# A message-passing kernel on one core: cycles of sixteen gathered groups and one picked group in place of eight and one

## The chip, the core and the metric

The kernel runs on one core of a Trainium2 chip. The metric is the device time of one execution in microseconds (us). A core has five engines that run their own instruction streams and meet through semaphores: TensorE (PE, matrix products), VectorE (DVE), ScalarE (ACT), GpSimd (POOL) and SyncE (SP, which here issues most of the transfers).

## What is computed

A graph layer over 12500 nodes and 400000 edges, sorted by destination:

```python
h = jnp.maximum(_layernorm(x, axis=-1), 0.0)            # 12500 x 48
tmp = jnp.concatenate([h[dst], h[src], edge_attr], 1)   # 400000 x (48 + 48 + 32)
m = jax.nn.relu(tmp @ W1 + b1) @ W2 + b2                # hidden 128, out 48
out = x + jax.ops.segment_sum(m, dst, num_segments=12500)
```

## The kernel before

**Start.** In seven chunks of fourteen tiles of nodes h is normalised and multiplied with the two halves of W1. The products go to two tables in HBM: a_table (for destinations, with b1) and b_table (for sources). h itself is also kept in SBUF as packed words (h_tab, 80 words per node, 99 blocks of 128 nodes, of which 98 hold nodes).

**Tiles and groups.** Edges are worked in tiles of 128. A group is four or three tiles (`STEP_TILES = (4, 3)`, alternating) whose destinations lie in a window of 48 nodes. For a group: z = onehot(dst) x rows of a_table + edge x W1 (one product per tile, `make_z`, L1286), plus the source's part; relu; sums over destinations (`make_sums`, L1294); for each pair of groups one product with W2 (`fold`, L1300) and an add into the output in SBUF (`add_out`, L1014).

**Three ways for the source's part.** Most groups are *gathered*: POOL issues one indirect DMA per tile, which fetches 128 rows of b_table (`gather_group`, L535), into one of four slots. The gather of group k waits for the copy of its indices (`take_idx`, L639, on ACT), which waits for the sums of group k-4, since these free the slot. Then DVE adds the gathered rows to z (`add_z`, L1001) and ACT applies relu (L655). Every eighth group is followed by a *picked* group of four tiles: no gather, the rows of h are picked out of h_tab by products with one-hot matrices. Per tile DVE makes nine 128x128 one-hot blocks (`key_hot`, L1025), PE makes two runs of nine accumulating products each, of 480 and of 400 columns (`run_p`, L1310), ACT copies the eleven parts with a mask (`pick`, L674), and DVE sums them (`sum_picked`, L1047) and, once per four tiles, unpacks the words. Then comes the picked group's *tail*: turn (L1320), z (L1333), relu, sums (L1341), fold (L1347), add (L1096). The first sixteen cycles also carry one *early* group each (64 tiles), whose rows were gathered straight from x during the start-up.

**Order.** All is written out by hand. There are CYCLES = 95 cycles; in cycle c each engine goes through the steps j = 0 to 7, one gathered group per step, k = 4 + 8c + j: PE makes z of k-1, sums of k-3, one run of the picked tiles (run j), and on even steps a fold. The runs of cycle c are picked in the same cycle, and their tail is worked off in cycle c+1 and its start in c+2. The last cycle has 8 + EXTRA = 12 groups and no picks. PE, ACT and DVE repeat a cycle's body in hardware loops, POOL loops over the gathers of a cycle. SP loads edges, destinations and rows of a_table for group k once z of group k-4 is made, and stores the front of the output when the last groups run.

Of the kernel before, what the change touches and what calls it, by code (L numbers as in the profile page):

```python
# [20 lines left out]
PERIOD = 8  # L21
BLOCKS = 9
RUN_PARTS = (6, 5)
PARTS = sum(RUN_PARTS)
# [16 lines left out]
CYCLES = 95  # L41
EXTRA = 4
EXTRA_TILES = EXTRA // 2 * TWO_STEPS
PAD_TILES = 3
COUNT_PIECES = 16
# [3 lines left out]
def gnn(nc, x_rows, x_main, x_last, x_t, src_t, src_p, dst_t, dst_n, edge_t, w1, b1, w2, b2, out_t):  # L49
# [36 lines left out]
    assert BLOCKS * PARTS >= node_tiles and RUN_PARTS[0] * words <= BANK and runs == PERIOD  # L86
    assert PERIOD == 2 * SLOTS and LEAD == SLOTS and early_tiles == EARLY_A + EARLY_B + EARLY_C
# [9 lines left out]
    with ctx:  # L97
# [30 lines left out]
        key_sb = sb("key_sb", [P, 3, p_cols])  # L128
# [212 lines left out]
        def _(sp):  # L341
# [14 lines left out]
            sp.dma_start(key_sb[:, 0, :].bitcast(I32), src_p).then_inc(src_in, 16)  # L356
# [23 lines left out]
            for c in range(chunks):  # L380
                if c == 2:
                    sp.wait_ge(base_ready, 1)
                    sp.dma_start(base_row, base_f[:]).then_inc(base_stored, 16)
                if c == 3:
                    sp.wait_ge(base_stored, 16)
                    sp.dma_start(base_bc, base_row.partition_broadcast(P)).then_inc(base_spread, 16)
                    sp.wait_ge(dst_float, 1)
                    sp.dma_start(dst_row, dst_nat).then_inc(dst_row_stored, 16)
                for k, (u0, u1) in enumerate(stores):
                    sp.wait_ge(ab_ready, c * units + u1)  # L390
                    j0, j1 = c * chunk_tiles + 2 * u0, c * chunk_tiles + 2 * u1
                    sp.dma_start(b_rows[:, j0:j1, :], ab_stage[:, c % 2, 2 * u0:2 * u1, 1, :]
                                 ).then_inc(b_stored[k][c % 2], 16)
                    sp.dma_start(a_rows[:, j0:j1, :], ab_stage[:, c % 2, 2 * u0:2 * u1, 0, :]
                                 ).then_inc(a_stored[k][c % 2], 16)
                if c == 5:
                    sp.dma_start(out_sb[:, win_at:bc_at], x_t[:, win_at:bc_at]).then_inc(xt_in, 16)
                    sp.wait_ge(key_step, 4)
                    sp.dma_start(key_row, key_sb[:, 2, :]).then_inc(key_stored, 16)
# [14 lines left out]
            def store_front(k):  # L414
                part = slice(k * front_piece, (k + 1) * front_piece)
                if k == 0:
                    sp.wait_ge(settled_ready, 1)
                    sp.wait_ge(out_added, fetched - late)
                    sp.wait_ge(p_out_added, place_p(items - 1, 0))
# [16 lines left out]
            def cycle(c, it, first=False, final=False, more=True):  # L436
                for j in range(PERIOD + EXTRA if final else PERIOD):
                    k = LEAD + c * PERIOD + j
                    if k >= SLOTS:
                        load_edges(k, it, False)  # L440
                        load_a(k, it)
                    if final and j >= 3 + EXTRA:
                        store_front(j - 3 - EXTRA)
                    if j == 0 and 0 < c <= EARLY:
                        load_tail(c - 1 + it, (c - 1 + it) * TILES, place_e(c - 1, it), c == 1)
                    if j == (4 if c <= EARLY else 0) and not first:
                        load_tail(p_group(c - 1, it), p_tile(c - 1, it), place_p(c - 1, it))
                    if j == PERIOD - 1 and more:
                        load_key(c + 1, it)
# [118 lines left out]
        def _(act):  # L568
# [130 lines left out]
            def cycle(c, it, first=False, final=False):  # L699
                for j in range(PERIOD + EXTRA if final else PERIOD):  # L700
# [20 lines left out]
                    if j == 4 and not first:  # L721
                        keep_tail_h(place_p(c - 1, it))
# [4 lines left out]
                    if c == 1 and j == 5:  # L727
                        act.wait_ge(early_ready, 4)
                    if j == 5 and c < EARLY:
                        keep_early(c, it)  # L730
                    if j == 6 and not first:
                        rectify_tail(place_p(c - 1, it))
# [20 lines left out]
            for k in range(fetched, fetched + 3):  # L753
                weigh_b2(k - 3, 0)
                rectify(k - 3, 0)
                if k % 2 == 0:
                    copy_sums(k - 3, 0)
                if k == fetched:
                    copy_sums_tail(place_p(items - 1, 0))
# [13 lines left out]
        def _(dve):  # L773
# [117 lines left out]
            def split_keys():  # L891
                dve.wait_ge(src_in, 32)
                src_f, part_f, key_f = key_sb[:, 0, :].bitcast(I32), key_sb[:, 1, :], key_sb[:, 2, :]
# [205 lines left out]
            def cycle(c, it, first=False, final=False, more=True):  # L1099
                for j in range(PERIOD + EXTRA if final else PERIOD):  # L1100
# [3 lines left out]
                    if j == 0 and not first:  # L1104
                        sum_picked(2, c - 1, it)
                    if j == 1 and not final:
                        key_hot(1, c, it)
# [3 lines left out]
                    if j == 3 and not first:  # L1111
                        dst_hot_t_tail(p_group(c - 1, it), place_p(c - 1, it))
                    if j == 3 and not final:
                        key_hot(2, c, it)
                    if j == 4 and not final:
                        sum_picked(0, c, it)
                    if j == 0 and 0 < c <= EARLY:
                        dst_hot_tail((c - 1 + it) * TILES, place_e(c - 1, it), c == 1)
                    if j == 4 and not first:
                        dst_hot_tail(p_tile(c - 1, it), place_p(c - 1, it))  # L1120
                    if j == 5 and not final:
                        key_hot(3, c, it)
                    if j == 6 and not final:
                        sum_picked(1, c, it)
                    if j == 7 and more:
                        key_hot(0, c + 1, it)
# [3 lines left out]
                    if j % 2:  # L1130
                        beside, after = None, None
                        if c > 1:
                            beside, after = {1: (place_p(c - 2, it), None), 3: (None, place_p(c - 2, it))}.get(j, (None, None))
# [11 lines left out]
                    if j == 7 and c < EARLY:  # L1145
# [7 lines left out]
                    if c in (EARLY, EARLY + 1):  # L1153
                        count_inside((c - EARLY) * PERIOD + j)
# [36 lines left out]
            for k in range(fetched, fetched + 3):  # L1191
                add_z(k - 3, 0)
                if k % 2:
                    add_out(k - 4, 0, None, place_p(items - 1, 0))
                    add_out_tail(p_group(items - 1, 0), place_p(items - 1, 0), 0, k - 4)
            add_out(fetched - 1, 0, place_p(items - 1, 0))
# [45 lines left out]
        def _(pe):  # L1242
# [61 lines left out]
            def run_p(r, c, it):  # L1304
                n, t, q = c + it, r // 2, r % 2
                if r >= 2 or c:
                    pe.wait_ge(p_picked, n * runs + r - 1)
                for i in range(BLOCKS):
# [5 lines left out]
                mm.then_inc(p_run_done, 1)  # L1314
# [41 lines left out]
            def cycle(c, it, first=False, final=False):  # L1356
                ends_e = 0 < c <= EARLY
                for j in range(PERIOD + EXTRA if final else PERIOD):
# [5 lines left out]
                    if j == 3 and not first:  # L1364
# [3 lines left out]
                    if j == 5 and not first:  # L1368
                        make_z_tail(place_p(c - 1, it))
                    if j == 7 and not first:  # L1370
                        make_sums_tail(place_p(c - 1, it))
                    if j == 7 and c < EARLY:
                        turn_e(c, it)
                    if not final:
                        run_p(j, c, it)
# [4 lines left out]
                    if j == 0 and c > 1:  # L1380
                        fold_tail(place_p(c - 2, it))
# [20 lines left out]
            for k in range(fetched, fetched + 3):  # L1402
# [5 lines left out]
                if k == fetched:  # L1408
                    fold_tail(place_p(items - 1, 0))
# [64 lines left out]
```

## Time and profile before

| | |
|---|---|
| median of 3 runs | 3469.36 us (3468.13 to 3474.51) |
| span of the profiled execution | 4774.3 us (its own time beside the span is not given apart) |
| mean granted PE clock in it | 0.850 of full speed |
| busy: PE / weight loads / POOL / DVE / ACT | 3927.4 / 3397.9 / 2613.2 / 2554.6 / 2043.4 us |
| indirect gathers | 2688, 948 ns each |
| DMA | 380.47 MB, 80 GB/s over the span |

How to read it: the profiled execution took over a third longer than the timed ones, so its durations of single instructions can be used, while its gaps, and the share that an engine was busy, have to be judged. "Idle before" names the wait of an engine and what ended it; "remote", or "another core or an unknown queue", is a wait that the profile can't put down to anything; "issue" one in which the engine waited for nobody.

### The profile page before, as it was taken

How to read it: one execution, taken by the hardware profiler on the slowest of the kernel's cores; microseconds unless marked ns; L12 is line 12 of the kernel's file. 1: busy time of each engine (PE TensorE's matmuls, PEld its weight loads, DVE VectorE, ACT ScalarE, POOL GpSimd, SP SyncE). 2: the span in 40 equal slices, each digit the busy share in tenths (PEclk: the TensorE clock that was granted, in tenths of full speed). 3: DMA queues.
4: the chain of work that ended last, by engine and by line, in shares of the span. 5: the costliest groups of instructions: out<-in, count | busy, mean ns of one | idle time of the engine just before them, and what ended most of it. 6: DMA issues, size and time to landing. Idle time of an engine off the chain costs nothing.

```text
span 4774.3 us, 95161 instructions
## 1 busy us (share of the span) xinstructions
PE 3927.4 (82%) x21992; PEld 3397.9 (71%) x21992; DVE 2554.6 (54%) x5906; ACT 2043.4 (43%) x7414; POOL 2613.2 (55%) x2766
## 2 busy tenths in 40 slices
PE   3788888888888888888888888888888888888887
PEld 3677777777777777777777777777777777777776
DVE  3655555565555555555555555555555555555553
ACT  2444444444444444444444444444444444444443
POOL 5455555555555555555555555555555555555555
PEclk9988888888888888888888888888888888888886
DMA  4522222222222222222222222222222222222223
GB/s 146 142 80 72 75 78 79 78 78 75 76 77 76 78 74 75 76 78 76 76 75 74 77 77 77 76 76 73 77 74 77 75 77 73 78 75 79 74 79 81
DMA packets 286658, 380.47 MB, mean 80 GB/s; under 512 B 90916, under 2 KB 190549, under 8 KB 285542
## 3 DMA queue, kind: packets, MB, share of 16 engines
q0 software_dynamic: 88064, 177.91, 14.7%
q1 hardware_dynamic: 198342, 201.58, 14.6%
q10 hardware_dynamic: 208, 0.49, 0.1%
q8 instruction: 16, 0.26, 0.0%
q14 instruction: 28, 0.23, 0.0%
HBM read 362.58 MB, written 17.04 MB: 80 GB/s over the span
## 4 chain that ended last, share of the span: by engine, by line
another core or an unknown queue 30%; issue 19%; DVE 18%; PE 14%; DVEq 11%; SPq 4%; ACT 4%; DMA 1%; ACTq 0%
PE ps L1310 6%; DVEq L1004 5%; DVE lhs L992 5%; PE ps L1286 3%; PE ps L1294 3%; DVE gath L1001 2%; DVE work L1047 2%; DVE onehot L979 2%; DVE p_hot L1025 2%; ACT work L674 2%; DVE nodes L1014 2%; SPq L411 1%; SPq L412 1%; DVEq L1093 1%
## 5 line engine op out<-in xcount | busy, mean ns | idle before, releaser
L535 POOL DMA_INDIRECT gath<-b_table,idx x2688 | 2549.3, 948 | 2127.3 <-ACT idx L639 1294.6
L1310 PE MATMUL ps<-h_tab,p_hot 128*128 128x480 f32 (+1 forms) x6768 | 1944.0, 431 | 259.5 <-issue 255.7
L1310 PEld LDWEIGHTS ps<-h_tab,p_hot 128*128 128x128 f32 x6768 | 1449.9, 226 | 467.6 <-issue 344.3
L674 ACT ACTIVATE work<-ps,work 128x80 f32<-128x80 f32 x4136 | 1039.1, 408 | 1675.3 <-remote 1458.2
L1286 PE MATMUL ps<-rhs,lhs 96*128 96x128 f32 x5376 | 906.6, 316 | 270.1 <-DVE gath L1001 124.3
L1286 PEld LDWEIGHTS ps<-rhs,lhs 96*128 96x128 f32 x5376 | 785.3, 219 | 403.1 <-issue 331.8
L1014 DVE TENSOR_TENSOR nodes<-ps,nodes 48x48 f32 x768 | 153.7, 200 | 1611.5 <-remote 1490.1
L1294 PE MATMUL ps<-onehot,gath 128*128 128x48 f32 x5376 | 799.6, 295 | 88.4 <-ACT gath L655 75.0
L1294 PEld LDWEIGHTS ps<-onehot,gath 128*128 128x128 f32 x5376 | 783.1, 221 | 109.1 <-ACT gath L655 95.0
L1025 DVE TENSOR_TENSOR p_hot<-work,ps 128x1152 fp32r<-128x1152 f32 x376 | 506.6, 1347 | 57.7 <-PE ps L1310 34.0
L992 DVE TENSOR_SCALAR_CACHE_REDUCE lhs<-nodes 48x512 f32<-48x512 f32 (+1 forms) x768 | 520.0, 677 | 32.0 <-issue 5.7
L655 ACT ACTIVATE gath<-gath 128x512 f32<-128x512 f32 (+1 forms) x768 | 441.2, 574 | 209.6 <-issue 118.9
L1001 DVE TENSOR_TENSOR gath<-ps,gath 128x512 f32<-128x512 f32 (+1 forms) x768 | 479.5, 624 | 53.4 <-issue 29.9
L1047 DVE TENSOR_REDUCE work<-work 128x80 f32<-128x880 f32 x376 | 398.1, 1059 | 0.0
L639 ACT COPY idx<-src_sb 128x4 int32 (+1 forms) x764 | 156.6, 205 | 515.1 <-remote 469.9
L979 DVE TENSOR_TENSOR onehot<-ps,dst_rel 128x192 f32<-128x192 f32 (+1 forms) x768 | 250.4, 326 | 123.3 <-remote 101.6
L648 ACT ACTIVATE b_deg<-b_bc,deg 48x48 f32<-48x48 f32 x768 | 258.2, 336 | 15.2
L1300 PEld LDWEIGHTS ps<-sums,w_sb 128*48 128x48 f32 x768 | 69.6, 134 | 228.9 <-issue 145.1
L1300 PE MATMUL ps<-sums,w_sb 128*48 128x96 f32 x768 | 155.7, 289 | 72.2 <-ACT sums L659 69.1
L659 ACT COPY sums<-ps 128x96 f32<-128x96 f32 x384 | 98.3, 256 | 199.6 <-issue 92.0
L1333 PE MATMUL ps<-rhs_p,work 128*128 128x128 f32 x880 | 140.4, 294 | 33.6 <-issue 33.3
L1341 PE MATMUL ps<-work 128*128 128x48 f32 x880 | 130.7, 290 | 18.3 <-issue 18.2
(128 smaller groups left out, 1640.8 us busy)
## 6 DMA issues: line engine op xcount, KB each, us to landing
nodes<-dst_row SPq DMA_DIRECT2D x494, 96.0 KB
gath<-b_table,idx POOLq DMA_INDIRECT x2688
nodes<-dst_row SPq DMA_DIRECT2D x384, 72.0 KB
lhs<-in_edge_t SPq DMA_DIRECT2D x384, 64.0 KB
work<-key_row SPq DMA_DIRECT2D x94, 256.0 KB
lhs<-in_edge_t SPq DMA_DIRECT2D x384, 48.0 KB
rhs<-a_table SPq DMA_DIRECT2D x768, 24.0 KB
work<-in_edge_t SPq DMA_DIRECT2D x220, 32.0 KB
```

Source lines behind the costliest of these rows:

```text
L535: pool.indirect_dma_start(gath[:, u, t, :], None, b_table, bass.IndirectOffsetOnAxis(ap=idx[:, u, t:t + 1], axis=0)).then_inc(gathered[u], 16)
L648: nc.scalar.activation(b2_deg[r:r + WIN, k // 2 % 2, :], b2_bc[0:WIN, :], ACT.Copy, scale=deg[:, u:u + 1]).then_inc(b2_ready, 1)
L655: nc.scalar.activation(z, z, ACT.Relu).then_inc(r_ready, 1)
L674: m = nc.scalar.activation(p_sel[:, t % 2, :, at_j], ps_run[:, q, j * words:(j + 1) * words], ACT.Copy, scale=p_mask[:, at_j, t:t + 1])
L979: nc.vector.tensor_tensor(onehot[:, u, 0:n, :], iota_ps.unsqueeze(1).to_broadcast([P, n, WIN]), dst_rel[:, ds(tile_of(k, it), n)].unsqueez ...
L992: nc.vector.tensor_scalar(lhs[0:WIN, u, 0:cols], dst_bc[:, u, 0:cols], first_node[:, ds(g, 1)], None, ALU.is_equal, ALU.add, accum_out=deg ...
L1001: nc.vector.tensor_tensor(z, ps_z[:, k % 2, 0:n * P], z, ALU.add).then_inc(z_added, 1)
L1025: nc.vector.tensor_tensor(p_hot[:, t % 2, :, :], p_key[:, t * P:(t + 1) * P].unsqueeze(1).to_broadcast([P, BLOCKS, P]), key_iota_ps.unsque ...
L1047: nc.vector.tensor_reduce(p_words[:, t, :], p_sel[:, t % 2, :, :], AX.X, ALU.add).then_inc(p_h_ready, 1)
L1286: mm = nc.tensor.matmul(ps_z[:, k % 2, t * P:(t + 1) * P], lhs[:, u, t * P:(t + 1) * P], rhs[:, u, :], start=True, stop=True)
L1294: mm = nc.tensor.matmul(ps_sum[:, k % 2 * WIN:(k % 2 + 1) * WIN], gath[:, u, t, :], onehot[:, u, t, :], start=(t == 0), stop=(t == step_ti ...
L1310: mm = nc.tensor.matmul(ps_run[:, q, 0:m * words].rearrange("p (j w) -> p j w", j=m), p_hot[:, t % 2, i, :], h_tab[:, first:first + BLOCKS ...
```

## The change

A cycle has sixteen gathered groups and one picked group in place of eight and one; there are 50 cycles in place of 95, and 32 groups in the last. Each of the eight runs is made as five and four products in two successive steps. The tail of a picked group is worked off wholly in the next cycle, at other steps, and so are the loads of keys and tails, the copies and the comparisons. The tiles of padding at the end go from 3 to 5.

```diff
-PERIOD = 8
+PERIOD = 16
+RUN_BLOCKS = (5, 4)
-CYCLES = 95
-EXTRA = 4
+CYCLES = 50
+EXTRA = 16
-PAD_TILES = 3
-COUNT_PIECES = 16
+PAD_TILES = 5
+COUNT_PIECES = PERIOD
...
# SP
-                    if final and j >= 3 + EXTRA:
-                        store_front(j - 3 - EXTRA)
+                    if final and 0 <= j - 7 - EXTRA < pieces:
+                        store_front(j - 7 - EXTRA)
-                    if j == (4 if c <= EARLY else 0) and not first:
+                    if j == (6 if c <= EARLY else 0) and not first:
                         load_tail(p_group(c - 1, it), p_tile(c - 1, it), place_p(c - 1, it))
-                    if j == PERIOD - 1 and more:
+                    if j == PERIOD - 2 and more:
                         load_key(c + 1, it)
...
# ACT
-                    if j == 0 and not first:
+                    if j == 1 and not first:
                         pick(runs - 1, c - 1, it)
-                    if j > 0 and not final:
-                        pick(j - 1, c, it)
+                    if j % 2 and 1 < j < PERIOD and not final:
+                        pick((j - 3) // 2, c, it)
-                    if j == 0 and c > 1:
-                        copy_sums_tail(place_p(c - 2, it))
+                    if j == 10 and not first:
+                        copy_sums_tail(place_p(c - 1, it))
-                    if j == 4 and not first:
+                    if j == 6 and not first:
                         keep_tail_h(place_p(c - 1, it))
...
# DVE
-                    if j == 2 and not first:
+                    if j == 4 and not first:
                         sum_picked(3, c - 1, it)
                         unpack_words(c - 1, it)
+                    if j in (3, 7, 11) and not final:
+                        key_hot((j + 1) // 4, c, it)
+                    if j in (6, 10, 14) and not final:
+                        sum_picked((j - 6) // 4, c, it)
-                    if j == 7 and more:
+                    if j == PERIOD - 1 and more:
                         key_hot(0, c + 1, it)
-                    if j == 1 and c > 1:
-                        add_out_tail(p_group(c - 2, it), place_p(c - 2, it), it, k - 4)
+                    if j == 11 and not first:
+                        add_out_tail(p_group(c - 1, it), place_p(c - 1, it), it, k - 4)
-                    if j == 0 and not final:
+                    if j == 2 and not final:
                         part_masks(c, it)
-                    if c in (EARLY, EARLY + 1):
-                        count_inside((c - EARLY) * PERIOD + j)
+                    if c == EARLY:
+                        count_inside(j)
...
# PE
-            def run_p(r, c, it):
+            def run_p(r, h, c, it):
                 n, t, q = c + it, r // 2, r % 2
-                if r >= 2 or c:
+                if h == 0 and (r >= 2 or c):
                     pe.wait_ge(p_picked, n * runs + r - 1)
-                for i in range(BLOCKS):
+                for i in range(RUN_BLOCKS[0] * h, RUN_BLOCKS[0] + RUN_BLOCKS[1] * h):
...
-                mm.then_inc(p_run_done, 1)
+                if h == 1:
+                    mm.then_inc(p_run_done, 1)
...
                     if not final:
-                        run_p(j, c, it)
+                        run_p(j // 2, j % 2, c, it)
-                    if j == 0 and c > 1:
-                        fold_tail(place_p(c - 2, it))
+                    if j == 10 and not first:
+                        fold_tail(place_p(c - 1, it))
```

## Rows read from the trace of the kernel before

**Rows 1.** Span and clock of the core; busy time of each engine (the page).
```profile
core 0: 4774.3 us, clock 0.850
...
PE 3927.4 (82%) x21992; PEld 3397.9 (71%) x21992; DVE 2554.6 (54%) x5906; ACT 2043.4 (43%) x7414; POOL 2613.2 (55%) x2766
```

**Rows 2.** Waits: engine, line, waited for, us in total, times, longest us.
```profile
DVE nodes L1014 <- remote: 1490.1, 307, 7.1
ACT work L674 <- remote: 1458.2, 279, 8.9
POOL gath L535 <- ACT idx L639: 1294.6, 388, 5.5
POOL gath L535 <- issue: 764.3, 2299, 2.9
```

**Rows 3.** Timelines of PE and DVE: start us, us, engine, line, idle before.
```profile
2043.94 0.33 PE L1301 MATMUL ps<-pair_ident,b_deg 112*48 112x96 f32 x2
...
2050.78 0.54 DVE L1014 TENSOR_TENSOR nodes<-ps,nodes 48x48 f32 x2 [5.92 <-remote]
```

**Rows 4.** Timeline of POOL, first and last of seven gathers.
```profile
2075.70 0.95 POOL L535 DMA_INDIRECT gath<-b_table,idx  x1 [2.84 <-ACT idx L639]
...
2083.27 0.95 POOL L535 DMA_INDIRECT gath<-b_table,idx  x1 [0.30 <-issue]
```

**Rows 5.** Timeline of PE, one pair of groups and more.
```profile
2082.64 0.37 PE L1300 MATMUL ps<-sums,w_sb 128*48 128x96 f32 x2
...
2084.92 0.60 PE L1320 MATMUL ps<-ident,p_h 128*48 128x128 f32 x4
2085.28 1.88 PE L1310 MATMUL ps<-h_tab,p_hot 128*128 128x400 f32 x9
2087.24 0.91 PE L1286 MATMUL ps<-rhs,lhs 96*128 96x128 f32 x6
...
2088.99 2.21 PE L1310 MATMUL ps<-h_tab,p_hot 128*128 128x480 f32 x9
2091.13 0.37 PE L1300 MATMUL ps<-sums,w_sb 128*48 128x96 f32 x2
...
2093.42 1.12 PE L1333 MATMUL ps<-rhs_p,work 128*128 128x128 f32 x8
2094.30 1.24 PE L1310 MATMUL ps<-h_tab,p_hot 128*128 128x400 f32 x5
```

**Rows 6.** Chain of work that ended last, start-up: start us, us, what.
```profile
12.44 0.87 PE ps L1249 x4
...
76.61 10.81 another core or an unknown queue
...
121.09 0.76 ACT p_hot L577
...
130.87 0.76 ACT p_hot L577
...
147.21 7.50 DMA a_table<-nodes
```

**Rows 7.** Timeline of POOL, first and last gather from b_table.
```profile
154.07 0.94 POOL L535 DMA_INDIRECT gath<-b_table,idx  x1 [68.34 <-DMA b_table<-nodes]
...
4761.43 0.94 POOL L535 DMA_INDIRECT gath<-b_table,idx  x1 [0.30 <-issue]
```

**Rows 8.** Groups by line: busy us, mean ns of one, idle before.
```profile
L535 POOL DMA_INDIRECT gath<-b_table,idx x2688 | 2549.3, 948 | 2127.3 <-ACT idx L639 1294.6 <-issue 764.3 <-DMA b_table<-nodes 68.3
...
L674 ACT ACTIVATE work<-ps,work 128x80 f32<-128x80 f32 x4136 | 1039.1, 408 | 1675.3 <-remote 1458.2 <-PE ps L1310 122.4 <-issue 94.3
...
L1025 DVE TENSOR_TENSOR p_hot<-work,ps 128x1152 fp32r<-128x1152 f32 x376 | 506.6, 1347 | 57.7 <-PE ps L1310 34.0 <-remote 17.9 <-issue 2.8
```

**Rows 9.** Timeline of PE, one odd step at a granted clock of 0.5.
```profile
2016.53 1.28 PE L1286 MATMUL ps<-rhs,lhs 96*128 96x128 f32 x6 [0.43 <-DVE gath L1001]
...
2022.62 0.56 PE L1300 MATMUL ps<-sums,w_sb 128*48 128x96 f32 x2
```

More of the change, by code:

```diff
@@ L85, in gnn @@
     assert n_tiles == ALL_TILES and cycles > EARLY + 5
-    assert BLOCKS * PARTS >= node_tiles and RUN_PARTS[0] * words <= BANK and runs == PERIOD
-    assert PERIOD == 2 * SLOTS and LEAD == SLOTS and early_tiles == EARLY_A + EARLY_B + EARLY_C
+    assert BLOCKS * PARTS >= node_tiles and RUN_PARTS[0] * words <= BANK and 2 * runs == PERIOD
+    assert sum(RUN_BLOCKS) == BLOCKS
+    assert PERIOD == 4 * SLOTS and LEAD == SLOTS and early_tiles == EARLY_A + EARLY_B + EARLY_C
     assert rounds * gen_cols * gen_k == n_nodes and front_piece * pieces == front
@@ L127, in gnn @@
         p_deg = sb("p_deg", [P, 1])
-        key_sb = sb("key_sb", [P, 3, p_cols])
+        key_sb = sb("key_sb", [P, 3, max(p_cols, chunk_tiles * whole // 2)])
         key_iota = sb("key_iota", [P, BLOCKS])
@@ L398, in _ @@
                     sp.wait_ge(key_step, 4)
-                    sp.dma_start(key_row, key_sb[:, 2, :]).then_inc(key_stored, 16)
+                    sp.dma_start(key_row, key_sb[:, 2, 0:p_cols]).then_inc(key_stored, 16)
                     sp.wait_ge(dst_row_stored, 16)
@@ L726, in cycle @@
                                              ).then_inc(early_std, 1)
-                    if c == 1 and j == 5:
+                    if c == 1 and j == 13:
                         act.wait_ge(early_ready, 4)
-                    if j == 5 and c < EARLY:
+                    if j == 13 and c < EARLY:
                         keep_early(c, it)
-                    if j == 6 and not first:
+                    if j == 8 and not first:
                         rectify_tail(place_p(c - 1, it))
@@ L892, in split_keys @@
                 dve.wait_ge(src_in, 32)
-                src_f, part_f, key_f = key_sb[:, 0, :].bitcast(I32), key_sb[:, 1, :], key_sb[:, 2, :]
+                src_f, part_f, key_f = (key_sb[:, n, 0:p_cols] for n in range(3))
+                src_f = src_f.bitcast(I32)
                 nc.vector.tensor_scalar(part_f, src_f, 1.0 / span, 0.25 / span - 0.5, ALU.mult, ALU.add).then_inc(key_step, 1)
@@ L1103, in cycle @@
                         add_z(k - 3, it)
[L1104 to L1107, printed above, removed]
-                    if j == 2 and not first:
+                    if j == 4 and not first:
                         sum_picked(3, c - 1, it)
                         unpack_words(c - 1, it)
-                    if j == 3 and not first:
+                    if j == 5 and not first:
                         dst_hot_t_tail(p_group(c - 1, it), place_p(c - 1, it))
[L1113 to L1116, printed above, removed]
+                    if j in (3, 7, 11) and not final:
+                        key_hot((j + 1) // 4, c, it)
+                    if j in (6, 10, 14) and not final:
+                        sum_picked((j - 6) // 4, c, it)
                     if j == 0 and 0 < c <= EARLY:
                         dst_hot_tail((c - 1 + it) * TILES, place_e(c - 1, it), c == 1)
-                    if j == 4 and not first:
+                    if j == 6 and not first:
                         dst_hot_tail(p_tile(c - 1, it), place_p(c - 1, it))
[L1121 to L1124, printed above, removed]
-                    if j == 7 and more:
+                    if j == PERIOD - 1 and more:
                         key_hot(0, c + 1, it)
@@ L1131, in cycle @@
                         beside, after = None, None
-                        if c > 1:
-                            beside, after = {1: (place_p(c - 2, it), None), 3: (None, place_p(c - 2, it))}.get(j, (None, None))
+                        if not first:
+                            beside, after = {11: (place_p(c - 1, it), None), 13: (None, place_p(c - 1, it))}.get(j, (None, None))
                         if ends_e and j == 5:
@@ L1140, in cycle @@
                         add_out(k - 4, it, after, beside)
-                    if j == 1 and c > 1:
-                        add_out_tail(p_group(c - 2, it), place_p(c - 2, it), it, k - 4)
+                    if j == 11 and not first:
+                        add_out_tail(p_group(c - 1, it), place_p(c - 1, it), it, k - 4)
                     if j == 5 and ends_e:
                         add_out_tail(c - 1 + it, place_e(c - 1, it), it, k - 4)
-                    if j == 7 and c < EARLY:
+                    if j == PERIOD - 1 and c < EARLY:
                         dst_hot_t_tail(c + it, place_e(c, it), first)
-                    if j == 0 and not final:
+                    if j == 2 and not final:
                         part_masks(c, it)
@@ L1193, in _ @@
                 if k % 2:
-                    add_out(k - 4, 0, None, place_p(items - 1, 0))
-                    add_out_tail(p_group(items - 1, 0), place_p(items - 1, 0), 0, k - 4)
-            add_out(fetched - 1, 0, place_p(items - 1, 0))
+                    add_out(k - 4, 0)
+            add_out(fetched - 1, 0)
             dve.wait_ge(flag_ready, 1)
@@ L1363, in cycle @@
                         make_sums_tail(place_e(c - 1, it))
-                    if j == 3 and not first:
+                    if j == 5 and not first:
                         turn_p(c - 1, it)
@@ L1367, in cycle @@
                         make_z_tail(place_e(c - 1, it))
-                    if j == 5 and not first:
+                    if j == 7 and not first:
                         make_z_tail(place_p(c - 1, it))
-                    if j == 7 and not first:
+                    if j == 9 and not first:
                         make_sums_tail(place_p(c - 1, it))
-                    if j == 7 and c < EARLY:
+                    if j == PERIOD - 1 and c < EARLY:
                         turn_e(c, it)
                     if not final:
-                        run_p(j, c, it)
+                        run_p(j // 2, j % 2, c, it)
                     if j % 2 == 0:
```

8 lines of the change are left out of this document (2 added, 6 removed).

## The prediction

> **What bounds the kernel now.** I read the page first, then the waits, then the timelines of POOL and PE, and last the chain of the start-up. The page's surprise is the span: 4774.3 us [rows 1] against a median of 3469.36 us. The profiled execution is 1305 us slower than the timed runs, so no share of its time may be read off as a share of the real time. The waits show where the extra sits: DVE before its output add (L1014) and ACT before its first picking copy (L674) wait 1490 and 1458 us for something that the profile can't name, and POOL waits 1295 us for the index copy L639 [rows 2]. Look at one of them: PE's fold starts at 2043.94 and takes 0.33 us, and DVE, idle for 5.92 us, makes the add that needs it at 2050.78 [rows 3]. PE's semaphores come late in this execution. I take that as a delay of the profiled execution, and look for what is left without it: the pace of each engine where it is not waiting.
>
> POOL first. Its seven gathers of two groups start from 2075.70 to 2083.27 [rows 4]; most intervals in that timeline are 1.25 us (0.95 busy, 0.30 until the next), and I use 1.252. A cycle of eight groups has 28 gathers: 28 x 1.252 = 35.06 us. Then PE at a granted clock of 1.0. From one fold to the next (two groups), 2082.64 to 2091.13, are 8.49 us, 0.36 of it the turn of the picked tiles; so 8.13 for the pair, of which the nine products of 400 columns take 1.96 (2085.28 to 2087.24) and the nine of 480 take 2.14 (2088.99 to 2091.13). The picked group's own work is 0.36 (turn), 0.88 (z, 2093.42 to 2094.30), about the same for its sums, which are as many records, and 0.4 for its fold: 2.5 us [rows 5]. PE per cycle: 4 x 8.13 + 2.5 = 35.0 us. The two engines are level, so the steady state alone doesn't say which is late.
>
> The whole time does. Start-up: the first turn starts at 12.44; in the undisturbed stretch a chunk of seven units takes 130.87 - 121.09 = 9.78 us; from the landing of the last stores, begun at 147.21 and awaited until 154.07, with the copy before it, I count 10.1 us behind the last unit [rows 6, 7]. With seven chunks: 12.4 + 68.5 + 10.1 = 91 us until the first gather, where the profiled execution needed 154.07, with waits such as the 10.81 us for nothing that it names [rows 6, 7]. From the last gather's start at 4761.43 to the span's end are 12.9 us [rows 1, 7]. So 91 + 2687 x 1.252 + 12.9 = 3468 us; the median is 3469.36. A POOL that gathers without a pause from its first to its last gather explains the timed runs within 2 us. I take POOL as the bound, with PE just behind it.
>
> **The change part by part.** Tiles, from the constants: before, 14 + 95 x 28 + 14 = 2688 are gathered and 94 x 4 = 376 picked; after, 14 + 50 x 56 + 56 = 2870 gathered and 49 x 4 = 196 picked; the 64 early tiles stay, and there are two more tiles of padding.
>
> Added, on POOL: 182 gathers, 182 x 1.252 = +227.9 us, with nothing to hide them. Bounds: from below the busy time alone, 0.948 [rows 8] (if all that lies between two gathers belonged to the profiler), +172.5; from above 0.948 plus the mean of the gaps in which POOL waited for nobody, 764.3 us over 2299 times = 0.332 [rows 2, 8], +233. I take 1.252, since the gap is 0.30 whether or not a semaphore or loop instruction lies in it, and since it closes the sum above.
>
> Removed, on PE: 180 picked tiles x 18 products, 3240 of 6768. Eighteen take 1.96 + 2.14 = 4.10 us [rows 5], so 738 us, and 45 groups' 2.5 us would be 112, which the z and sums of the added gathered tiles (182 against 180) take back. A pair of groups now has one run of nine instead of two: 8.13 - 2.05 = 6.08 us. PE per cycle of sixteen: 8 x 6.08 + 2.5 = 51.1 us against POOL's 56 x 1.252 = 70.1. The saving goes wholly into PE's waiting, under POOL's cover. ACT loses 1980 of 4136 picking copies, which hold 1039 us: 497 us. DVE loses 180 comparisons of 1.347 us [rows 8], 242 us, and 180 sums that I put at no more. Neither sets the pace; DVE's 2554.6 us [rows 1] are 27 a cycle of 35 before and, less 4 x 2.7, some 43 of 70 after. SP loses 45 loads of keys and seven groups' balance of other loads (+52 gathered, -45 picked); it works groups ahead of PE. Price of all of these: nothing, as long as POOL is late.
>
> Moved: the run in two parts (five, four) issues the same products, with a step between. A run's buffer is still waited for one step behind its pick, and between its end and ACT's use there are now two steps. The tail (turn, z, sums, fold, output add) ends in the next cycle at steps 10 and 11, instead of in the second next; only the next tail's load and comparisons are queued behind it, and they have a cycle of sixteen steps. The counting moves into one cycle: even at a comparison's 1.35 us each, 16 x 1.35 = 22 us go into DVE's 27 idle ones. The key load stands one step ahead of the comparison that reads it, where both stood in the same step. The front's store starts nine groups from the end instead of five and lies beside the last gathers. I cost these at nothing; with POOL's cover gone each would be a few tenths per cycle, times 50, so 10 to 20 us.
>
> What could make it worse is POOL waiting for a free slot: group k needs the sums of group k-4. Three groups are issued between, 10.5 x 1.252 = 13.1 us, for landing, add, relu and sums; were each of these 2 us with its queueing, 8 us, it would still be covered.
>
> Sum: 3469.4 + 227.9 = **3697 us** (from the ground up, 91 + 2869 x 1.252 + 12.9 = 3696).
>
> One place where the skill speaks otherwise. The gather is 1.25 us from start to start [rows 4]. The Trainium skill, "DMA: Bandwidth & Descriptors", section "Latency and other measured facts", gives about 1 us for what GpSimd needs to emit one DMA; by that figure 2870 gathers would be an estimated 2870 us, POOL would have been idle a fifth of the time before, and the change would gain. The trace doesn't agree: 0.95 busy, and 0.30 behind it.
>
> **The rivals.**
> A, the gather is cheaper when it is not profiled (the other side: faster). Place: the gap behind L535. Then PE set the 3469 us, and afterwards POOL sets 91 + 2870 g + 12. Break-even is g = 1.173, 6.3% under the row. With half the gap, g = 1.10: 3260 us. For it: the profiled execution is stretched elsewhere, and PE's 35.0 us explain the cycle as well. Against: POOL has few records beside its gathers, and the 103 us of start and end in the sum would have to be 130 and more longer, unless PE paused. Chance 0.08.
> B, break-even, g between 1.170 and 1.176, within 7 us of before: 0.02.
> C, POOL had pauses before and the gather is a little cheaper: g = 1.20 gives 91 + 12 + 3444 = 3547; up to about 3640. For it: two level engines coupled through four slots seldom leave no pause. Against: the sum leaves 2 us for pauses. 0.11.
> D, PE at the lower clock becomes late. PE was busy for 82% of the span at a mean granted clock of 0.850 [rows 1]; with 73% load it may sit more in the lower of its two levels, 1.2 GHz. There an odd step takes 2022.62 - 2016.53 = 6.09 us against 2091.13 - 2087.24 = 3.89 at 2.4 GHz [rows 5, 9], 1.57 times. A pair would be 6.08 x 1.57 = 9.5 us, more than POOL's 8.76. It decides once some 84% of the time is at the lower level ((1 - f)/6.08 + f/9.5 = 1/8.76); wholly there it would be 91 + 50 x (8 x 9.5 + 3.9) + 60 for the lead and the last groups, about 4150 us; bursts that outrun the slots would add 1 to 3%, 3750 to 3800. Against: a PE that falls behind is busy without a gap, and in the stretch of rows 5, where it was, it had 2.4 GHz. 0.06.
> The Trainium skill, "TensorE: Matmul & The Clock Gate", section "HAM oscillation — how this bites in real kernels", warns that gaps between matmuls bring the slow clock back; that rule alone would name D, and the mean of 0.850 agrees with it.
> That the change doesn't do what it says can't be: the counts of tiles follow from the constants.
>
> **How the numbers follow.** The forecast, POOL the bound before and after, 3640 to 3745: 0.73. Faster 0.08 (A), same 0.02 (B), slower 0.90 (the forecast, C, D). A measurement of this kernel tells some 0.2%, 7 us, from no change. The range leaves out A, B, the low end of C and the high one of D: 3600 to 3750.
>
> **What would show it.** 2870 gathers at 1.25 us. PE busy well under the 3927 us of before [rows 1], 3528 products of the runs, a mean clock under 0.85. In the profiled execution POOL waits less for L639 per gather, and the span comes nearer to the median. A time under 3469 would say that POOL's gap belongs to the profiler; one over 3750 that POOL waits for sums.

## The result and the profile after

The changed kernel takes 3726.17 us (median of 5, 3708.09 to 3729.66) against 3468.13 us for the kernel before: a ratio of 1.0735, with a 95% interval of 1.072 to 1.0749. It is slower by 258 us, where 228 were forecast; the time lies in the range. The profiled execution of the changed kernel is the fastest of the five: it took 3708.09 us, 18 less than the median, and its span is 3706.2. The first profile of the kernel before, with its 4774 us, was an accident of that one execution, whose cause stays open: a second profile of it, below, has a span of 3466.6.

The page of the changed kernel: first its core, with the mean granted clock of PE (1.0 is 2.4 GHz, 0.5 is 1.2 GHz), then the busy times, the chain of work that ended last, and two of the costliest groups:

```profile
core 0: 3706.2 us, clock 0.790
...
PE 3221.8 (87%) x18504; PEld 2880.2 (78%) x18504; DVE 2140.3 (58%) x5311; ACT 1583.8 (43%) x5436; POOL 2783.0 (75%) x2948
...
PE 42%; POOL 22%; issue 18%; DMA 10%; DVE 4%; DVEq 2%; ACT 1%; SPq 1%; POOLq 0%; ACTq 0%
...
L537 POOL DMA_INDIRECT gath<-b_table,idx x2870 | 2710.8, 945 | 890.1 <-issue 800.1
...
L1302 PE MATMUL ps<-h_tab,p_hot 128*128 128x480 f32 (+1 forms) x3528 | 1115.7, 452 | 0.0
```

The gathers are 2870 and cost 945 ns each, close to the 948 of [rows 8], and the gap behind them is again 0.30 us. PE's busy time must not be compared with the 3927 us of [rows 1], which belong to the disturbed execution. The second profile of the kernel before has, at a mean clock of 0.989:

```profile
PE 3229.8 (93%) x21992; PEld 2908.7 (84%) x21992; DVE 2553.3 (74%) x5906; ACT 2068.7 (60%) x7414; POOL 2612.5 (75%) x2766
```

So PE has 3488 records fewer than before and is recorded busy for just as long, 3222 us against 3230: what it lost in work it spends at the lower clock, whose mean is now 0.790. DVE and ACT lost 413 and 485 us, near the 484 (at most) and 497 that the prediction counted. The waits that the profile could put down to nothing, some 1450 us each for DVE and ACT in [rows 2], are gone. POOL's wait for the index copies is 90 us in 246 waits, where [rows 2] have 1295; each such wait holds the usual 0.30 us, 74 us in all, so only some 16 us are lost by them (engine, line, waited for, us, times, longest):

```profile
DVE gath L1002 <- DMA gath<-b_table,idx: 939.6, 534, 5.9
...
POOL gath L537 <- issue: 800.1, 2624, 0.5
...
POOL gath L537 <- ACT idx L641: 90.0, 246, 3.2
```

DVE waits 940 us for POOL's transfers, where it waited 614 in the second profile of the kernel before. The chain above puts 42% down to PE and 22% to POOL, and by it alone one would call PE the bound; POOL's own timeline, nearly without gaps, and the first two experiments say otherwise. In that timeline, these are the last gather before b_table is read, the first from b_table, and the last one:

```profile
93.13 0.94 POOL L525 DMA_INDIRECT early_c<-in_x_rows,src_sb  x1 [0.30 <-issue]
94.38 0.94 POOL L537 DMA_INDIRECT gath<-b_table,idx  x1 [0.30 <-issue]
...
3694.01 0.94 POOL L537 DMA_INDIRECT gath<-b_table,idx  x1 [0.30 <-issue]
```

So 94.4 + 2869 x 1.249 + 12.2 (from the last start to the end of the span) = 3690 us, and the span is 3706. Of the 2869 intervals between gathers 2848 are under 1.4 us, with a mean of 1.2488; the other 21 hold 16.9 us beyond it. These excesses are called pauses from here on. One group of them, in the timeline of POOL:

```profile
1897.06 0.94 POOL L537 DMA_INDIRECT gath<-b_table,idx  x1 [0.30 <-issue]
1899.99 0.94 POOL L537 DMA_INDIRECT gath<-b_table,idx  x1 [1.98 <-ACT idx L641]
...
1905.40 0.94 POOL L537 DMA_INDIRECT gath<-b_table,idx  x1 [0.72 <-ACT idx L641]
...
1909.78 0.94 POOL L537 DMA_INDIRECT gath<-b_table,idx  x1 [0.94 <-ACT idx L641]
```

POOL stood for the index copy, the copy for the sums that free the slot (1899.02, 4.27 us of waiting for PE):

```profile
1899.02 0.20 ACT L641 COPY idx<-src_sb 128x4 int32 x1 [4.27 <-PE ps L1286]
```

And what PE did until then, by stretches (us; busy of PE, its weight loads, DVE, ACT, POOL; granted clock; DMA share; GB/s):

```profile
1850.00:1860.00 10.00, 6.96 (x32) 6.33 (x31) 4.55 (x11) 2.84 (x9) 7.55 (x9) 0.63 0.46 112
1860.00:1870.00 10.00, 10.00 (x42) 9.26 (x42) 5.55 (x12) 3.59 (x13) 7.56 (x9) 0.50 0.37 97
1870.00:1880.00 10.00, 10.00 (x40) 8.66 (x39) 3.39 (x11) 3.37 (x12) 7.56 (x9) 0.50 0.31 86
1880.00:1890.00 10.00, 10.00 (x43) 9.26 (x42) 7.02 (x18) 3.58 (x13) 7.01 (x8) 0.50 0.33 86
1890.00:1900.00 10.00, 10.00 (x43) 8.72 (x43) 5.33 (x13) 3.26 (x12) 6.19 (x8) 0.50 0.29 77
1900.00:1907.00 7.00, 7.00 (x28) 6.07 (x27) 3.41 (x9) 3.04 (x12) 5.05 (x6) 0.50 0.23 62
1907.00:1914.00 7.00, 7.00 (x55) 6.43 (x55) 3.48 (x10) 3.29 (x11) 4.84 (x6) 0.99 0.34 98
```

From 1860 to 1907 PE is recorded busy without a gap at a clock of 0.50, that is 1.2 GHz, and only then gets 2.4 GHz back. The clock fell while PE stood idle for 3.04 us, until 1853.76. POOL's share drops from 7.55 of 10 when PE's lateness has used up the slots: PE's folds in this stretch start 10.4 us apart (1873.67, 1884.02, 1894.43 in its timeline) for a pair of groups, whose seven gathers take POOL 8.74 us. There are eleven stretches of over 30 us at the lower clock, and all fifteen pauses behind the first 150 us lie in six of these stretches or within 3 us after them. The other four timed runs, 3724 to 3730 us, had clocks of 0.773 to 0.777 against this one's 0.790. By the same sum they would have some 35 us of pauses; that is inferred, as no trace of such an execution was kept.

### The profile page after: what moved, and what is told of

The parts are those of the page before. It is cut to its first block, busy times and chain, and to the rows that moved or that the text cites. A ratio compares the mean times of both kernels' runs of the same rounds, so it can differ in the third digit from the quotient of the medians.

```text
span 3706.2 us, 81994 instructions
## 1 busy us (share of the span) xinstructions
PE 3221.8 (87%) x18504; PEld 2880.2 (78%) x18504; DVE 2140.3 (58%) x5311; ACT 1583.8 (43%) x5436; POOL 2783.0 (75%) x2948
## 4 chain that ended last, share of the span: by engine, by line
PE 42%; POOL 22%; issue 18%; DMA 10%; DVE 4%; DVEq 2%; ACT 1%; SPq 1%; POOLq 0%; ACTq 0%
POOL gath L537 22%; PE ps L1278 14%; PE ps L1286 11%; PE ps L1302 11%; DMA gath<-b_table,idx 9%; DVE gath L1002 2%; PE ps L1292 1%; PE ps L1326 1%; PE ps L1252 1%; PE ps L1293 1%; PE ps L1334 1%; DVEq L1005 1%; ACT idx L641 1%; DVE lhs L993 0%; PE ps L1313 0%
## 5 line engine op out<-in xcount | busy, mean ns | idle before, releaser
L537 POOL DMA_INDIRECT gath<-b_table,idx x2870 | 2710.8, 945 | 890.1 <-issue 800.1
L1278 PE MATMUL ps<-rhs,lhs 96*128 96x128 f32 x5740 | 1057.6, 338 | 446.1 <-DVE gath L1002 420.2
L1278 PEld LDWEIGHTS ps<-rhs,lhs 96*128 96x128 f32 x5740 | 946.2, 242 | 584.5 <-issue 487.4
L1302 PE MATMUL ps<-h_tab,p_hot 128*128 128x480 f32 (+1 forms) x3528 | 1115.7, 452 | 0.0
L1286 PE MATMUL ps<-onehot,gath 128*128 128x48 f32 x5740 | 914.3, 310 | 11.4 <-ACT gath L657 11.4
L1302 PEld LDWEIGHTS ps<-h_tab,p_hot 128*128 128x128 f32 x3528 | 750.5, 235 | 46.4
L676 ACT ACTIVATE work<-ps,work 128x80 f32<-128x80 f32 x2156 | 530.9, 398 | 0.0
L641 ACT COPY idx<-src_sb 128x3 int32 (+3 forms) x816 | 159.4, 195 | 536.4 <-PE ps L1286 530.6
L1026 DVE TENSOR_TENSOR p_hot<-work,ps 128x1152 fp32r<-128x1152 f32 x196 | 263.4, 1344 | 0.0
L1048 DVE TENSOR_REDUCE work<-work 128x80 f32<-128x880 f32 x196 | 207.6, 1059 | 0.1
L1293 PE MATMUL ps<-pair_ident,b_deg 112*48 112x96 f32 x820 | 159.1, 281 | 0.0
```

The lines of the kernel that those rows point to most:

```text
L537: pool.indirect_dma_start(gath[:, u, t, :], None, b_table, bass.IndirectOffsetOnAxis(ap=idx[:, u, t:t + 1], axis=0)).then_inc(gathered[u], 16)
L676: m = nc.scalar.activation(p_sel[:, t % 2, :, at_j], ps_run[:, q, j * words:(j + 1) * words], ACT.Copy, scale=p_mask[:, at_j, t:t + 1])
L1278: mm = nc.tensor.matmul(ps_z[:, k % 2, t * P:(t + 1) * P], lhs[:, u, t * P:(t + 1) * P], rhs[:, u, :], start=True, stop=True)
L1286: mm = nc.tensor.matmul(ps_sum[:, k % 2 * WIN:(k % 2 + 1) * WIN], gath[:, u, t, :], onehot[:, u, t, :], start=(t == 0), stop=(t == step_ti ...
L1293: nc.tensor.matmul(ps_out, b2_deg[:, k // 2 % 2, :], pair_ident[:], start=False, stop=True).then_inc(folded, 1)
L1302: mm = nc.tensor.matmul(ps_run[:, q, 0:m * words].rearrange("p (j w) -> p j w", j=m), p_hot[:, t % 2, i, :], h_tab[:, first:first + BLOCKS ...
```

## The experiments

**Is the excess over 3690 us PE's lateness at the lower clock?** Two kernels change PE's work in opposite directions. The first gives it more:

```diff
-                for i in range(RUN_BLOCKS[0] * h, RUN_BLOCKS[0] + RUN_BLOCKS[1] * h):
+                blocks = list(range(RUN_BLOCKS[0] * h, RUN_BLOCKS[0] + RUN_BLOCKS[1] * h))
+                extra = 6 if h == 0 else 0
+                for n_done, i in enumerate([0] * extra + blocks):
...
-                        start=(i == 0), stop=(i == BLOCKS - 1))
+                        start=(i == 0), stop=(i == BLOCKS - 1 or n_done < extra))
```

> The changed kernel; each of the eight runs of a cycle makes its first product six more times before the run proper (2352 more products of 400 or 480 columns; the output is the same). In the changed kernel POOL's gathers without a pause would end it at 94.4 + 2869 x 1.249 + 12.2 = 3690 us, it was measured at 3726. Theory P (the 36 us are pauses of POOL for sums that PE makes late while it sits at 1.2 GHz): more work keeps PE at 2.4 GHz, mean granted clock 0.9 or more, pauses gone, 3690 to 3700 us, faster than the changed kernel although PE does some 490 us more. Rival W (PE's work lies on the path in part): the time rises by 50 to 490 us. Rival O (the 36 us come from the other moves, from SP or the end): 3726 as before.

Measured 3697.15 us (3695.63 to 3697.31), pauses of 5.6 us in all, every one of them within the first 145 us. The second takes PE's work away:

```diff
-                for i in range(RUN_BLOCKS[0] * h, RUN_BLOCKS[0] + RUN_BLOCKS[1] * h):
+                for i in (0,) if h == 0 else (BLOCKS - 1,):
```

> The changed kernel with seven of nine products left out of every run (2744 of 3528; the picked rows are then wrong, all other work stays). Theory P: PE at 1.2 GHz then needs about 59 us of a cycle's 70, so it can stay at the low clock and is never late: mean granted clock under 0.7, pauses gone, 3690 to 3700 us. Rival W: PE's work is on the path, 3726 less up to 550 us. Rival O: 3726 stays.

Measured 3695.98 us (3694.29 to 3696.39), pauses of 4.9 us. The core's span and mean clock in the one and in the other:

```profile
core 0: 3694.1 us, clock 0.934
```

```profile
core 0: 3694.1 us, clock 0.606
```

2352 products more or 2744 fewer end at the same microsecond: PE's work is not on the path, but for the 30 us. Both are 30 us faster than the changed kernel, and both have lost the pauses, the one at a mean clock of 0.934, the other at 0.606, where PE has too little to do to be late. Theory P holds, W and O fall. One thing the first run doesn't tell apart: with the six extra products a run is eleven and four, so it is not only more work but also a less even spread, and a less even spread alone will do the same below.

**Are the gathers the price, and how much room had PE before?** The fourth gather of each four-tile group is left out, in both kernels:

```diff
-                for t in range(step_tiles(k)):
+                for t in range(step_tiles(k) if k < LEAD else 3):
                     pool.indirect_dma_start(
...
-                dve.wait_ge(gathered[u], 16 * n * fills(k, it))
+                dve.wait_ge(gathered[u], 16 * (3 * fills(k, it) + n - 3))
```

> The kernel before, with the fourth gather of every four-tile group left out (382 of 2688, from the fifth group on; the tile's add uses what lies in the slot, so those messages are wrong). POOL alone would need 94.4 + 2305 x 1.249 + 12.2 = 2985 us. Theory of the prediction (PE was just behind POOL, 35.0 us a cycle against 35.06): PE takes over at once, 3340 to 3450 us at a clock near 1. Rival (PE had room before): 2985 to 3300 us.

Measured 3227.65 us (3227.01 to 3229.09). The expectation missed and the rival's band holds it: PE had room. The chain of this run by engine, and PE's folds one cycle apart:

```profile
PE 97%; DVE 1%; issue 1%; DMA 1%; ACT 0%; POOL 0%; SPq 0%; DVEq 0%; ACTq 0%; POOLq 0%
```

```profile
2001.87 0.37 PE L1300 MATMUL ps<-sums,w_sb 128*48 128x96 f32 x2
...
2033.90 0.37 PE L1300 MATMUL ps<-sums,w_sb 128*48 128x96 f32 x2
```

Here PE really is the bound, and a cycle of eight groups takes it 32.03 us, not 35.0.

> The changed kernel with the same cut, 408 of 2870 gathers. POOL alone: 94.4 + 2461 x 1.249 + 12.2 = 3180 us; PE at 2.4 GHz needs 51 us of a cycle's 60. Theory: 3180 to 3240 us, the price of a gather again about 1.25 us. Rival (something else than the number of gathers made the change slower): over 3400 us.

Measured 3257.86 us (3246.08 to 3267.11), a miss of 18 us over the upper end, and far below the rival's 3400. The profiled run has 85 us of pauses, at a mean clock of 0.88; of the 73 us of them behind the first 150 us, 55 end in a stretch at half clock or within 3 us after it. That fits a PE that at 1.2 GHz is late sooner when a cycle leaves it 60 us instead of 70. The 408 gathers saved 468 us: 408 x 1.249 = 510, less what this kernel has more of pauses.

**Does the split of the runs make the lateness?** Nine products in the even step, none in the odd one:

```diff
-RUN_BLOCKS = (5, 4)
+RUN_BLOCKS = (9, 0)
...
-                if h == 1:
+                if h == 0:
                     mm.then_inc(p_run_done, 1)
```

> The changed kernel with each run's nine products in the even step and none in the odd one (the split of the runs undone, all else stays). Theory P (pauses come from PE at 1.2 GHz being late; POOL's gathers set the rest): never under 3690 us; 3700 to 3760, since an even step at the low clock is longer and may outrun the slots more often. Rival M (the splitting itself costs): faster than the changed kernel's 3726, 3690 to 3710.

Measured 3695.41 us (3695.03 to 3696.09), so rival M was right and the 3700 to 3760 of theory P wrong. There is one stretch of over 30 us at half clock, and that is in the last groups, which have no runs; pauses are 4.5 us. The waits of POOL for L641, again with 0.30 us in each of them, to be read against 90.0 above:

```profile
POOL gath L537 <- ACT idx L641: 62.5, 195, 2.3
```

A step between the two, `RUN_BLOCKS = (7, 2)`:

> The changed kernel with each run made as seven and two products in place of five and four (same products). With nine and none it took 3695 us, with five and four 3726. Theory S (an even spread of the runs lets PE sit at 1.2 GHz without a gap for 30 to 58 us, and the lateness collects; a bunched run doesn't): between them, nearer to 3695, and fewer stretches over 30 us at half clock than the eleven of the changed kernel. Rival (any work of a run in the odd step costs the 31 us, since it stands before the next sums): 3720 to 3730.

Measured 3695.76 us (3693.65 to 3703.69), clock 0.826, one long stretch, again the last. Its slowest execution, 3703.69, is the profiled one: it has 3 us of pauses, and its gathers stand 1.2515 us apart on the mean instead of 1.249, which over 2869 of them is the 8 us. Seven and two is as good as nine and none; the 31 us belong to the even spread. Since these ran on other chips than the changed kernel, it and the unsplit one were run once more, side by side:

> The changed kernel once more, unchanged, on one chip with the next one: the versions with nine and none and with seven and two products were timed on other chips than the changed kernel was. If the 31 us between them belong to the split of the runs, it takes 3710 to 3730 us here too, at a mean clock of 0.77 to 0.79. If they belong to the chip or the moment, it takes 3693 to 3700.

Measured 3719.14 us, five runs of 3695.50 to 3728.77 at clocks of 0.769 to 0.798.

> The changed kernel with nine and none again, on the same chip as the run before this one. If the split is the cause: 3695 us, and no more than one stretch over 30 us at half clock. If the chip: the same as the run before this one, whichever that is.

Measured 3695.52 us, 3694.86 to 3695.96, at 0.828 to 0.833. (Its last groups have two long stretches at half clock, at 3541 and 3578 us, where one was expected.) Side by side the difference of the medians is 24 us where it was 31. The split kernel scatters over 33 us and the unsplit over 1. The profiled run of the split one is its 3695.50: six stretches of over 30 us, and only 5 us of pauses. So a long stretch at the low clock doesn't cost in itself; in the traces it costs where PE's lateness outruns the slots before the clock rises.

**What the kernel before does.** A second profile of it:

> The kernel before, unchanged, for a second profile of it. If the first profile's 4774 us were a property of this kernel under the profiler, it is long again, with late semaphores of PE. If they were an accident of that execution, the span is 3466 us, POOL gathers at 1.249 us from about 94 us on with pauses of at most 10 us in all, and PE has some 3 us of waiting in a cycle of 35.

Measured 3467.91 us, ratio 0.9999. Its core, its wait at the output add and its index wait, to be read against [rows 1, 2]:

```profile
core 0: 3466.6 us, clock 0.989
```

```profile
POOL gath L535 <- ACT idx L639: 99.2, 318, 2.6
...
DVE nodes L1014 <- PE ps L1301: 9.7, 4, 3.7
```

The 1490 us before the output add are 9.7 here. The first gather from b_table stands at 95.24, 2687 more follow at 1.2488, pauses are 4.4 us, and 11.4 are left to the end: 3466 us. In its timeline PE waits for the add of the gathered rows:

```profile
1518.96 0.91 PE L1286 MATMUL ps<-rhs,lhs 96*128 96x128 f32 x6 [0.58 <-DVE gath L1001]
...
1523.53 1.13 PE L1286 MATMUL ps<-rhs,lhs 96*128 96x128 f32 x8 [0.56 <-DVE gath L1001]
```

Then PE's room was tried from its own side, each run with its first product once more:

```diff
-                for i in range(BLOCKS):
+                for n_done, i in enumerate([0] + list(range(BLOCKS))):
...
-                        start=(i == 0), stop=(i == BLOCKS - 1))
+                        start=(i == 0), stop=(i == BLOCKS - 1 or n_done == 0))
```

> The kernel before, each run with its first product made once more (752 more products, 8 a cycle, about 1.6 us of PE a cycle; the output is the same). The prediction's reading (PE 35.0 us a cycle, level with POOL): 3468 + 94 x 1.6 = 3600 to 3620 us. The reading after the run with fewer gathers (PE 32.0 us a cycle, 3 us of room): 3468 us, within 0.3%.

Measured 3481.71 us (ratio 1.004, 1.0027 to 1.0054): 14 us, where PE was expected to do some 150 more and is recorded busy for 133 more (3362.8 against 3229.8), and a little over the 0.3% expected. Its pauses, 18.6 us, lie in the first fifth, in the cycles with an early group, where PE has that group's tail too and was busy for all of the stretch from 300 to 600 us. In the later cycles the extra product is hidden.

**Turned round: a larger share picked.** The kernel before with smaller gathered groups, first 24 gathered and 4 picked tiles a cycle, then 26 and 4 (the cuts show the constants; the layout of the destinations' buffers follows them):

```diff
-STEP_TILES = (4, 3)
+STEP_TILES = (3, 3)
...
-CYCLES = 95
-EXTRA = 4
+CYCLES = 108
+EXTRA = 10
...
-PAD_TILES = 3
+PAD_TILES = 1
...
```

> The kernel before with the idea of the change turned round, a larger share of picked tiles: gathered groups of three and three tiles in place of four and three, so a cycle is 24 gathered and 4 picked tiles, 108 cycles, 10 groups more in the last, one tile of padding; 2634 gathers. The output is the same. If gathers are the price: 94.4 + 2633 x 1.249 + 12.5 = 3395 us, PE behind it with about 29.8 of a cycle's 30.0 us. So 3395 to 3440 us, faster than the kernel before. Rival (PE, or DVE with some 26 us of 30 a cycle, becomes late by more groups): 3440 to 3600 us.

Measured 3489.60 us (ratio 1.006, 1.0047 to 1.0074): 21 us slower, and the rival's band holds it. By its chain it is PE that ends last, with 30.48 us a cycle where 29.8 were put; 108 of these alone are 3292.

```profile
PE 96%; DVE 1%; issue 1%; DMA 1%; POOL 1%; ACT 0%; DVEq 0%; SPq 0%; ACTq 0%; POOLq 0%
```

```diff
-STEP_TILES = (4, 3)
+STEP_TILES = (4, 3, 3, 3)
...
-CYCLES = 95
-EXTRA = 4
+CYCLES = 101
+EXTRA = 8
...
-PAD_TILES = 3
+PAD_TILES = 4
...
```

> The kernel before with gathered groups of 4, 3, 3 and 3 tiles: 26 gathered and 4 picked tiles a cycle, 101 cycles, 8 groups more in the last, 2665 gathers. The output is the same. With 28 gathered (before) POOL set the end at 3468, with 24 PE did at 3490 (30.48 us a cycle). POOL: 94.4 + 2664 x 1.249 + 12 = 3433 us. PE: 101 x 31.3 + some 190 = 3350 us. Theory: 3433 to 3445 us, POOL without pauses, faster than the kernel before by 0.7 to 1.0%. Rival (level engines make pauses): 3445 to 3470 us.

Measured 3458.09 us, ratio 0.9971 (0.996 to 0.9982): 10 us faster than the kernel before and the fastest that computes the whole layer, but the expectation, 3433 to 3445, missed, and the rival's 3445 to 3470 holds it. POOL sets it: 98.3 + 2664 x 1.2495 + 12.0 = 3439, plus 17.5 us of pauses, again in the first sixteen cycles, and the first gather stands 3 us later. Of the mixes tried the best has a smaller share of gathers than the kernel before, by a hair, and than the changed one, by much. The size of the groups changed along with the mix, so the share alone isn't shown to be the cause of the 10 us.

## Why the prediction was right, and where it was off

**The bound: right.** POOL gathers nearly without a pause before and after: 4.4 and 16.9 us of pauses in the traces. For start and end the sum had 91 + 12.9 us; the traces have 95.2 + 11.4 before and 94.4 + 12.2 after. The way to the 91 was wrong: I built it from the chunks of the node products, but the timeline shows POOL issuing its 64 early gathers, from 4.4 us on, without a wait right up to the first gather from b_table, 1.41 us apart on the mean, since some of them are busy for up to 2.5 us. The start-up, too, is POOL's. That the two ways come within 4 us of each other was luck.

**182 gathers x 1.252 = 227.9 us: right**, 182 x 1.2488 = 227.3, and the medians of the unsplit kernel and of the kernel before timed with it are 227.3 us apart (3695.41 and 3468.15). Rivals A and B fall: with a cheaper gather the kernel before would have run at PE's pace, 3228 us as in the run with fewer gathers, not 3468. C falls too, since the kernel before has 4.4 us of pauses and 1.2488 us a gather.

**"PE per cycle: 35.0 us. The two engines are level": wrong.** It is 32.03. The pair that I read, 2082.64 to 2091.13 [rows 5], had no wait marked on the run of 400 columns or on the z behind it, but took 1.96 + 1.06 us there, where the undisturbed pair takes 1.73 + 0.66. PE had 3 us of room in 35. The forecast didn't rest on it, C and part of A did. From the same pair comes the 4.10 us of eighteen products; undisturbed they take 1.73 + 2.14 = 3.87, so PE was spared 697 us at 2.4 GHz and not 738. The sign "PE busy well under the 3927 us of before" was met only against the disturbed execution: against the second profile PE's busy time didn't fall.

**"The run in two parts issues the same products ... I cost these at nothing": the step that failed.** The split costs 31 us in the median of the one set of runs and 24 in that of the other (3726 and 3719 against 3695 us), and it is the whole difference between forecast and result: 258 = 227 for the gathers + 31, to within a microsecond. The error stayed inside the range, which was 105 us wide. All other moves together cost nothing that can be seen: without the split the kernel takes 3695.4, against 3690 + 1.9 (what a run's time has over its span) + 4.5 of pauses.

**Rival D: the mechanism was real, its chance too small, its argument wrong.** I held against it that a PE that falls behind is busy without a gap and then has 2.4 GHz. The stretch from 1860 to 1907 refutes that. A pair of groups wholly at the lower clock takes PE 10.4 us there, where the prediction had 9.5. D's price for bursts that outrun the slots, 1 to 3%, was 0.8% (0.6% in the second set). By the Trainium skill, "TensorE: Matmul & The Clock Gate", section "HAM oscillation — how this bites in real kernels", gaps between matmuls bring the low clock back. The trace agrees: the clock falls during PE's idle 3.04 us in the stretch from 1850 to 1860, and over the whole kernel, where PE's busy share is 87% instead of 93%, the mean is 0.790 instead of 0.989; the 0.850 that the prediction set beside this warning was the disturbed execution's. The trace shows more than the warning: the clock then stays low through 47 us of records without a gap.

**The other two engines and SP: right**, as the unsplit kernel shows. **The slots, "it would still be covered": not so in the long stretches at 1.2 GHz.** The paragraph put 8 us on landing, add, relu and sums against the 13.1 us of three groups' gathers, and had no term for a PE that falls behind from pair to pair: at 1.2 GHz it loses 10.4 - 8.74 = 1.6 us a pair, and POOL's index copy then waited for the sums (the pauses of 1899 to 1910).

What stays open: why PE at an even load of five and four products stays at the lower clock for so long, and with seven and two or nine and none gets out of it. The runs show that it does so, not which property of the work the chip responds to. Whether the split kernel runs into pauses differs between executions of the same program (3695 to 3730 us). The two that were traced took 3708 and 3695.5 us; that pauses are also the 35 us of those near 3730 is carried over from them and not shown.

## What to carry to other kernels

Where two engines share a kind of work, such as rows gathered by one or picked by the other, count what each costs its own engine, and move work only away from the engine that is never idle: here 697 us were taken off PE, which had 3 us of room in 35, and 227 put on POOL, which had none. A profile that is a third longer than the timed run is to be taken again before its gaps or even its dense stretches are read; single durations held (0.95 us a gather), the pace of a chain of engines did not (35.0 against 32.0 us). A busy time is no measure of work when the clock moves: PE's was the same with 3240 products fewer. And the chain that ended last can name an engine (PE, 42%) whose work can be raised or cut without moving the end. When PE has room, spreading its work evenly over the steps wasn't free here: try to keep the products of a run together, and look at the mean clock and the scatter of the runs.

## What the runs showed of the hardware that was not expected

PE was granted 1.2 GHz for 47 us during which the profile records it busy without a gap, and 2.4 GHz after it (rows of 1860 to 1914 above). With the same products bunched there is no such stretch over 30 us before the last groups. With 2352 products more a kernel was faster, 3697 against 3726 us, at a mean clock of 0.934 against 0.79; the same products bunched as nine and none gave 3695 at 0.825, so the speed doesn't need the extra work, and the higher clock came with it.

An indirect gather of 128 rows costs POOL 1.249 us from start to start, 0.94 busy and 0.30 behind it: this is the median in twelve of the fourteen traces, with 2306 to 2870 gathers from b_table each. It isn't a constant of the chip. In two executions, the disturbed one of the kernel before and the profiled one of seven and two, the median is 1.252, and in the start-up the 64 early gathers stand 1.39 to 1.48 us apart on the mean in the undisturbed traces, with single ones busy for up to 2.7 us.
